# A graph-mixing and affinity kernel with its opening loads, mixing precision and weight products rearranged

## The edit

- SyncE loads adj and x tile 0 first, then the bias as one row, the other three x tiles, and then W_V and W_O; the loads of the second pair's x wait for the mixing of the first pair. W_lang is loaded in two halves, and the two gate scalars come last.
- The first pair is mixed with plain fp32 matmuls on unsplit operands: 8 matmuls in place of 16 fp32r passes. The bias row is spread over the partitions by a matmul.
- All four chunks of Wvo are made of fp32r passes, the first too; the last chunk comes behind the transposes of the first pair. Wvo stays in PSUM, and its high and low parts are taken from there.
- VectorE normalises two of the first pair's four tiles. GpSimd splits all of the second pair's x. The factor 2 on W_lang and W_grav is dropped, and the constants behind it are changed to fit.

```diff
-WARM_UPS = 7
+WARM_UPS = (7, 1)
...
+        bias_row = row_r
...
-        MIX = ((0, 1, 2, 3), (4, 5, 6, 7))
-        HT = ((0, 1, 2, 3), (4, 5, 6, 7))
-        WVO, LO_SUM = (4, 5, 6, 7), 3
+        MIX = ((4, 5, 6, 7), (4, 5, 6, 7))
+        HT = ((4, 5, 6, 7), (4, 5, 6, 7))
+        WVO, INEXACT, BIAS = (0, 1, 2, 3), 2, 3
         ZL, ZG = (0, 1, 2, 3), (4, 5, 6, 7)
...
             def load_wvo(v):
-                sp.dma_start(wv_raw[:, v], w_v_c[:, v]).then_inc(wvo_loaded[v], 16)
-                sp.dma_start(wo_raw[:, v], w_o_c[:, v]).then_inc(wvo_loaded[v], 16)
-            load_wvo(0)
+                sp.dma_start(wv_raw[:, v], w_v_c[:, v]).then_inc(wv_loaded[v], 16)
+                sp.dma_start(wo_raw[:, v], w_o_c[:, v]).then_inc(wo_loaded[v], 16)
+            def load_x0(t):
+                sp.dma_start(x_raw[:, t], x_pairs[0][:, t]).then_inc(x0_loaded[t], 16)
             sp.dma_start(mask[:], adj.rearrange("(j p) m -> p j m", p=P)).then_inc(adj_loaded, 16)
-            for t in range(T):
-                sp.dma_start(x_raw[:, t], x_pairs[0][:, t]).then_inc(x0_loaded[t], 16)
-            load_wvo(1)
-            sp.dma_start(bias_b[:], bias.broadcast_to([P, D])).then_inc(bias_loaded, 16)
+            load_x0(0)
+            sp.dma_start(bias_row[0:1, :], bias).then_inc(bias_loaded, 16)
+            for t in range(1, T):
+                load_x0(t)
+            for v in range(C):
+                load_wvo(v)
+            for b in range(PAIR):
+                sp.wait_ge(mix_ready, J * b + J)
+                sp.dma_start(x_raw[:, tiles_of(b)], x_pairs[1][:, tiles_of(b)]).then_inc(x1_loaded[b], 16)
+            for half in range(2):
+                sp.dma_start(wl_raw[:, 2 * half:2 * half + 2], w_lang_c[:, 2 * half:2 * half + 2]).then_inc(wl_loaded[half], 16)
+            for half in range(2):
+                sp.dma_start(wg_raw[half], w_grav_c[:, 2 * half:2 * half + 2]).then_inc(wg_loaded[half], 16)
             sp.dma_start(scal[:, 0:1], gate.broadcast_to([P, 1])).then_inc(gates_loaded, 16)
             sp.dma_start(scal[:, 1:2], log_sigma.broadcast_to([P, 1])).then_inc(gates_loaded, 16)
-            for v in range(2, C):
-                load_wvo(v)
-            sp.wait_ge(x0_split_even, PAIR)
-            sp.wait_ge(x0_split_odd, PAIR)
-            for b in range(PAIR):
-                sp.dma_start(x_raw[:, tiles_of(b)], x_pairs[1][:, tiles_of(b)]).then_inc(x1_loaded[b], 16)
-            sp.dma_start(wl_raw[:], w_lang_c).then_inc(wl_loaded, 16)
-            for half in range(2):
-                sp.dma_start(wg_raw[half], w_grav_c[:, 2 * half:2 * half + 2]).then_inc(wg_loaded, 16)
...
-            nc.gpsimd.memset(minus_half[:], -0.5)
-            nc.gpsimd.memset(sig[:], 1.0)
             nc.gpsimd.memset(ident[:], 0.0).then_inc(ident_made, 1)
             pool.wait_ge(ident_made, 1)
             nc.gpsimd.affine_select(out=ident[:], in_=ident[:], compare_op=ALU.not_equal, fill=1.0, base=0,
                                     pattern=[[0, J], [-1, P]], channel_multiplier=1).then_inc(ident_made, 1)
-            for t in (0, 2):
-                pool.wait_ge(x0_hi, t + 1)
-                lo(x_s[1][:, t], x_raw[:, t], x_s[0][:, t]).then_inc(x0_split_even, 1)
+            nc.gpsimd.memset(minus_half[:], -0.5)
+            nc.gpsimd.memset(sig[:], 1.0)
+            for v in (0, 1):
+                pool.wait_ge(wvo_in_hi, 2 * v + 1)
+                lo(wv_s[1][:, v], wv_raw[:, v], wv_s[0][:, v]).then_inc(wv_lo[v], 1)
+                pool.wait_ge(wvo_in_hi, 2 * v + 2)
+                lo(wo_s[1][:, v], wo_raw[:, v], wo_s[0][:, v]).then_inc(wo_lo[v], 1)
+            norm_factors(0, 0, 0, T)
+            for b in range(PAIR):
+                pool.wait_ge(x1_hi, b + 1)
+                lo(x_s[1][:, tiles_of(b)], x_raw[:, tiles_of(b)], x_s[0][:, tiles_of(b)]).then_inc(x1_split, 1)
             pool.wait_ge(mix_made, 1)
             nc.gpsimd.affine_select(out=mask[:], in_=mask[:], compare_op=ALU.not_equal, fill=0.0, base=0,
                                     pattern=[[P, J], [-1, N]], channel_multiplier=1).then_inc(mask_made, 1)
-            pool.wait_ge(wvo_in_hi, 3)
-            lo(wv_s[1][:, 2], wv_raw[:, 2], wv_s[0][:, 2]).then_inc(wv_lo[2], 1)
-            pool.wait_ge(wvo_in_hi, 4)
-            lo(wo_s[1][:, 2], wo_raw[:, 2], wo_s[0][:, 2]).then_inc(wo_lo[2], 1)
-            norm_factors(0, 0, 0, 2)
-            pool.wait_ge(wvo_in_hi, 5)
-            lo(wv_s[1][:, 3], wv_raw[:, 3], wv_s[0][:, 3]).then_inc(wv_lo[3], 1)
-            norm_factors(0, 1, 2, T)
-            pool.wait_ge(x1_hi, 1)
-            lo(x_s[1][:, tiles_of(0)], x_raw[:, tiles_of(0)], x_s[0][:, tiles_of(0)]).then_inc(x1_split, 1)
             for half in range(2):
                 pool.wait_ge(wg_hi, half + 1)
                 cs = slice(2 * half, 2 * half + 2)
                 lo(wg_s[1][:, cs], wg_raw[half], wg_s[0][:, cs]).then_inc(wg_split, 1)
-            for c in range(C):
-                pool.wait_ge(wvo_hi, c + 1)
-                lo(wvo_s[1][:, c], wvo_raw[:, c], wvo_s[0][:, c]).then_inc(wvo_split, 1)
-            norm_factors(0, 2, T, 2 * T)
+            norm_factors(0, 1, T, 2 * T)
...
+            def wvo_hi_of(c):
+                act.wait_ge(wvo_ready, c + 1)
+                hi(wvo_s[0][:, c], bank[WVO[c]][:]).then_inc(wvo_hi, 1)
...
-            for t in range(T):
-                act.wait_ge(x0_loaded[t], 16)
-                hi(x_s[0][:, t], x_raw[:, t]).then_inc(x0_hi, 1)
-            for v in range(1, C):
-                act.wait_ge(wvo_loaded[v], 32)
+            act.wait_ge(bias_spread, 1)
+            nc.scalar.copy(bias_b[:], bank[BIAS][:]).then_inc(bias_made, 1)
+            for v in range(C):
+                act.wait_ge(wv_loaded[v], 16)
                 hi(wv_s[0][:, v], wv_raw[:, v]).then_inc(wvo_in_hi, 1)
+                act.wait_ge(wo_loaded[v], 16)
                 hi(wo_s[0][:, v], wo_raw[:, v]).then_inc(wvo_in_hi, 1)
+            for t in (0, 1):
+                normalize(0, 1, 0, t, h[0], mixed).then_inc(h_ready, 1)
+            for b in range(PAIR):
+                act.wait_ge(x1_loaded[b], 16)
+                hi(x_s[0][:, tiles_of(b)], x_raw[:, tiles_of(b)]).then_inc(x1_hi, 1)
+            ht_his(0)
+            for half in range(2):
+                cs = slice(2 * half, 2 * half + 2)
+                act.wait_ge(wl_loaded[half], 16)
+                hi(wl_s[0][:, cs], wl_raw[:, cs]).then_inc(wl_hi, 1)
+                if half == 0:
+                    wvo_hi_of(0)
+            for c in range(1, C):
+                wvo_hi_of(c)
+            for half in range(2):
+                act.wait_ge(wg_loaded[half], 16)
+                hi(wg_s[0][:, 2 * half:2 * half + 2], wg_raw[half]).then_inc(wg_hi, 1)
             act.wait_ge(gates_loaded, 32)
             nc.scalar.activation(scal[:, 2:3], scal[:, 0:1], ACT.Exp, scale=-1.0).then_inc(gates_exp, 1)
             nc.scalar.activation(scal[:, 3:4], scal[:, 1:2], ACT.Exp).then_inc(gates_exp, 1)
-            act.wait_ge(mix_ready, T)
-            for b in range(PAIR):
-                act.wait_ge(x1_loaded[b], 16)
-                hi(x_s[0][:, tiles_of(b)], x_raw[:, tiles_of(b)]).then_inc(x1_hi, 1)
-            for t in (0, 1):
-                normalize(0, 1, 0, t, h[0], mixed).then_inc(h_ready, 1)
-            for t in (2, 3):
-                normalize(0, 2, 0, t, h[0], mixed).then_inc(h_ready, 1)
-            for c in range(C):
-                act.wait_ge(wvo_ready, c + 1)
-                act.wait_ge(wv_lo[C - 1], 1)
-                nc.scalar.copy(wvo_raw[:, c], bank[WVO[c]][:]).then_inc(wvo_saved, 1)
-            ht_his(0)
-            act.wait_ge(wg_loaded, 32)
-            for half in range(2):
-                nc.scalar.activation(wg_raw[half], wg_raw[half], ACT.Identity, scale=2.0).then_inc(wg_doubled, 1)
-            for half in range(2):
-                act.wait_ge(wg_doubled, half + 1)
-                hi(wg_s[0][:, 2 * half:2 * half + 2], wg_raw[half]).then_inc(wg_hi, 1)
-            for c in range(C):
-                act.wait_ge(wvo_saved, c + 1)
-                hi(wvo_s[0][:, c], wvo_raw[:, c]).then_inc(wvo_hi, 1)
...
-            act.wait_ge(wl_split, 1)
+            act.wait_ge(wl_split, C)
             for t in range(T):
-                normalize(0, 3, 1, t, h[1], mixed).then_inc(h_ready, 1)
+                normalize(0, 2, 1, t, h[1], mixed).then_inc(h_ready, 1)
...
+            def wl_lo(c):
+                dve.wait_ge(wl_hi, c // 2 + 1)
+                lo(wl_s[1][:, c], wl_raw[:, c], wl_s[0][:, c]).then_inc(wl_split, 1)
+            def wvo_lo(c):
+                dve.wait_ge(wvo_hi, c + 1)
+                lo(wvo_s[1][:, c], bank[WVO[c]][:], wvo_s[0][:, c]).then_inc(wvo_split, 1)
...
             nc.vector.tensor_copy(mix_s[0][:], mix_w[:]).then_inc(mix_made, 1)
             dve.wait_ge(mix_made, 3)
-            lo(mix_s[1][:], mix_w[:], mix_s[0][:]).then_inc(mix_made, 1)
-            dve.wait_ge(mix_made, 4)
```

(185 more changed lines are left out.)

## What the kernel has to compute

```python
x = layernorm(x + einsum('bnf,nm->bmf', x, adj * adj) + bias)      # x is 32 x 256 x 512
z_l, z_g, v = x @ W_lang.T, x @ W_grav.T, x @ W_V.T
zn = z_l / max(norm(z_l), 1e-8)
A_l = relu(zn @ zn.T) * not_eye
A_g = exp(-max(sq + sq.T - 2 * z_g @ z_g.T, 0) / (2 * sigma**2)) * not_eye
K_l, K_g = (A * adj / max(rowsum(A * adj), 1e-8) for A in (A_l, A_g))
K = sigmoid(gate) * K_l + (1 - sigmoid(gate)) * K_g
out = layernorm(x + (K @ v) @ W_O.T)
```

## Where the time went without the edit

| what | before |
|---|---|
| time, median of 3 runs (lowest, highest) | 144.76 us (142.41, 156.47) |
| span of the profiled execution, slowest core (lowest core) | 154.4 us (139.3) |
| span of core 0, at a mean granted clock of 0.997 | 140.0 us |
| TensorE busy on core 0, 0 to 35 us | 23.67 of 35 us |
| TensorE busy on core 0, 35 to 120 us | 85.00 of 85 us |
| VectorE, ScalarE, GpSimd busy on core 0, whole span | 87.03, 60.44, 39.94 us |
| DMA rate on core 0, 5 to 25 us | 226 to 306 GB/s in each stretch of 5 us |
| longest load to landing: W_grav, second half | 14.8 us |

### Its profile

The page is one execution under the profiler, slowest core; times in us unless marked ns, Lnnn a source line. Parts: engine busy times, 40 slices in busy tenths (PEclk is TensorE's granted clock), DMA queues, the critical chain, the costliest instruction groups (busy, mean ns, idle before and its releaser), DMA issues.

```text
span 154.4 us, 1801 instructions; the slowest of 8 cores (139.3 to 154.4 us)
## 1 busy us (share of the span) xinstructions
PE 142.5 (92%) x668; PEld 121.5 (79%) x668; DVE 86.6 (56%) x189; ACT 60.6 (39%) x104; POOL 39.8 (26%) x55
## 2 busy tenths in 40 slices
PE   7829996899999999999999999999999999999950
PEld 7316884888888889998888888888999888888950
DVE  0396998999411222362326167116245789678582
ACT  3152665997119211341233241126125321538520
POOL 2071789319980000200060000000003060013511
PEclk9996999699888888888888888888888888888885
DMA  4896999100000000000000000000000000000193
GB/s 137 220 302 206 250 345 250 61 0 2 0 0 2 4 0 0 0 0 0 0 4 0 0 0 0 0 0 4 0 0 0 0 6 0 2 0 0 51 353 140
DMA packets 5161, 9.03 MB, mean 58 GB/s; under 512 B 672, under 2 KB 928, under 8 KB 5152
## 3 DMA queue, kind: packets, MB, share of 16 engines
q1 hardware_dynamic: 5152, 8.92, 18.9%
HBM read 6.82 MB, written 2.10 MB: 58 GB/s over the span
## 4 chain that ended last, share of the span: by engine, by line
PE 78%; POOL 6%; DMA 5%; SPq 4%; DVE 2%; issue 1%; ACT 1%; POOLq 0%; ACTq 0%
PE bank L770 67%; DMA aff<-w_o_t 5%; PE bank L854 4%; PE bank L820 3%; PE bank L801 3%; POOL zl_t_lo L262 2%; POOL ln_rstd L271 2%; SPq L234 1%; SPq L228 1%; POOL ln_nmr L273 1%; POOL zg_t_lo L262 1%; SPq L229 1%; PE bank L848 1%; DVE last_stats L613 1%; ACT h L343 1%
## 5 line engine op out<-in xcount | busy, mean ns | idle before, releaser
L279 POOL TENSOR_TENSOR r_l<-guarded,minus_half 128x4 f32<-128x4 f32 x2 | 2.0, 1006 | 54.4 <-DVE guarded L541 54.4
L488 DVE SCALAR_TENSOR_TENSOR zg_t_lo<-zg_t_hi,bank 128x512 fp32r<-128x512 f32 x8 | 5.5, 688 | 18.1 <-ACT zg_t_hi L354 18.1
L485 DVE TENSOR_TENSOR v_lo<-bank,v_hi 128x512 fp32r<-128x512 f32 (+1 forms) x9 | 5.7, 629 | 13.2 <-ACT v_hi L338 13.2
L338 ACT ACTIVATE v_hi<-bank 128x512 fp32r<-128x512 f32 (+1 forms) x9 | 5.0, 550 | 19.9 <-PE bank L770 19.9
L488 DVE SCALAR_TENSOR_TENSOR zl_t_lo<-zl_t_hi,bank 128x512 fp32r<-128x512 f32 x8 | 5.5, 684 | 12.4 <-ACT zl_t_hi L354 12.4
L354 ACT ACTIVATE zl_t_hi<-bank 128x512 fp32r<-128x512 f32 x8 | 4.8, 598 | 16.6 <-PE bank L770 16.6
L354 ACT ACTIVATE zg_t_hi<-bank 128x512 fp32r<-128x512 f32 x8 | 4.8, 595 | 16.1 <-PE bank L770 16.1
L770 PE MATMUL bank<-zg_t_hi 128*128 128x256 f32 x32 | 8.7, 306 | 0.0
L770 PE MATMUL bank<-zl_t_lo,zl_t_hi 128*128 128x256 f32 x32 | 8.6, 304 | 0.0
L770 PE MATMUL bank<-zg_t_lo,zg_t_hi 128*128 128x256 f32 x32 | 8.6, 305 | 0.0
L770 PE MATMUL bank<-zl_t_hi 128*128 128x256 f32 x32 | 8.6, 304 | 0.0
(11 more groups left out here) (153 smaller groups left out, 425.0 us busy)
## 6 DMA issues: line engine op xcount, KB each, us to landing
y<-w_v SPq DMA_DIRECT2D x4, 256.0 KB, 7.1
aff<-w_o_t SPq DMA_DIRECT2D x4, 256.0 KB, 7.6
x_raw<-x SPq DMA_DIRECT2D x4, 256.0 KB, 6.0
x_raw<-x SPq DMA_DIRECT2D x2, 512.0 KB, 8.0
h<-w_lang_t SPq DMA_DIRECT2D x1, 1024.0 KB, 10.8
out<-y SPq DMA_DIRECT2D x1, 1024.0 KB, 4.8
out<-mixed SPq DMA_DIRECT2D x4, 256.0 KB, 3.0
k_nm<-w_grav_t SPq DMA_DIRECT2D x1, 512.0 KB, 12.6
```

The source lines that it names most:

```text
L338: return nc.scalar.activation(dst, src, ACT.Identity)
L485: return nc.vector.tensor_tensor(dst, src, hi_part.bitcast(F32), ALU.subtract)
L488: return nc.vector.scalar_tensor_tensor(dst, hi_part.bitcast(F32), -2.0, double, ALU.mult, ALU.add)
```

## A guess before measuring

The opening up to the first projection was taken to bound the kernel: mixing to 13.5 us, statistics 20.6, norm factors 23.2, normalising 25.0, then 2.0, 2.7 and 3.6 to 33.3, against 33.9 before; so 143.2 us, range 140.6 to 145.8.

## On the chip

The kernel now needs 1.9% more time.

| | time, us (runs) | kernel before, us (runs) | ratio, 95% interval |
|---|---|---|---|
| the change, first chip | 144.87, 144.64 to 145.45 (4) | 143.58, 142.32 to 156.47 (4) | 1.0186, 1.0148 to 1.0223 |
| the change, second chip | 144.96, 143.70 to 146.07 (13) | 145.17, 142.98 to 150.32 (23) | 1.0065, 1.0023 to 1.0106 |

A forecast was written before the change was run, and what follows sets the result against it.

The forecast's parts named there:

- the opening alone decides: Before the first projection: TensorE is busy without a gap from 35 to 120 us, so only moving that projection, at 33.92 us, counts.
- the wait for W_lang: Last wait before the first projection: W_lang lands at 26.53 us, splits take 7.4 us more; the change removes this wait.
- another chain moves in: Mixing, sums, norm factors, normalising, transposes, last Wvo chunk and second mixing now lead to the first projection, at 33.3 us.
- end of the plain matmuls: First pair's mixing: eight plain matmuls from 5.2 us, about 1.0 us each, end near 13.5 us.
- start of the sums: VectorE, behind the count of inexact weights: sums start near 15.0 us, 1.0 us later than before.
- end of the statistics: After the first mixing: sums and statistics take 5.6 us, to 20.6 us.
- norm factors done: After the statistics: norm factors, now one group, take 2.6 us, of which the power is 1.79, to 23.2 us.
- normalised tiles: Ahead of the transposes: normalising ends near 25.0 us, against 27.36 us before.
- first projection 33.3: End of the opening: the first projection comes at 33.3 us against 33.9 us, a gain of 0.6 us.
- From the transposes on: Up to the first projection: transposes 2.0 us, last Wvo chunk 2.7 us, second pair's mixing 3.6 us.
- The step that failed: End of the first mixing: a plain matmul is two records, about 1.0 us each, so eight end near 13.5 us.
- The rival named for a slower kernel: First mixing at 1.24 us a matmul, GpSimd's x1 splits behind: projection some 3 us later, 147.8 us; slower by over 2%: 0.12.

## Afterwards

### Why the prediction was close on half of the cores and wrong on the time

The main cause of the slower kernel: the change makes TensorE's first work the head of the chain, and puts a bias matmul of a single row there, behind which the clock stays at 1.2 GHz until 9.3 to 12.5 us on half of the cores or more. The eight plain matmuls of the first mixing run through that time. With that matmul over 128 rows in place of one, and nothing else altered but that its tile is zeroed ahead of the load, the kernel went from 144.96 to 143.67 us on one chip, and from 0.65% above the kernel before to 0.4% below it. That is about the gain that was forecast, though its interval (0.9905 to 1.0014) doesn't tell it from none. In the three profiles with one-row matmuls (two of the change, one of the kernel before with such matmuls added) the clock rose at 9.3 to 12.5 us on 18 of 24 cores; in the three with the 128-row matmul it rose by 6.9 us on 23 of 24.

Point by point:

- The forecast was 143.2 us, a gain of 0.6 us and no change by the measure of 2%. Measured were 144.87 us and a ratio of 1.0186 (1.0148 to 1.0223), and 1.0065 (1.0023 to 1.0106) on a second chip: slower on both, by ratios whose intervals don't hold 1. The time lies in the range; the direction was wrong.
- That the opening alone decides, since TensorE is busy without a gap behind it: right. From the first projection to the end it is 106.0 to 106.2 us on every core after the change, and 105.9 to 106.1 us on the cores of before at full clock.
- That the wait for W_lang, which landed at 26.53 us before, goes away and another chain moves in: right. It no longer stands in the chain of any of the eight cores.
- The terms, against the four cores whose clock rose by 5.1 us (core 0 as the example): end of the plain matmuls 13.5 us, measured 13.1; start of the sums 15.0, measured 14.8; end of the statistics 20.6, measured 20.3; norm factors done 23.2, measured 23.3; normalised tiles 25.0, measured 24.9; first projection 33.3, measured 33.8. The first agreement is in part luck: the matmuls were to start at 5.2 us and take 1.0 us each; they started near 6.2 us, behind the bias matmul and a warm-up (1.38 and 0.42 us), and took 0.86 us each. From the transposes on it took 8.9 us in place of the 8.3 forecast; 0.43 us of this is a wait for GpSimd's split of the second pair's x, which the sum put at no cost (the forecast had it only in the rival for a slower kernel).
- The step that failed is the end of the first mixing: "one is two records, about 1.0 us each, so they end near 13.5 us", taken from one core at its upper clock and applied to all eight. The bias matmul and the extra warm-up ahead of them were given neither a duration nor an effect. In their place the runs showed, on core 2 with its late clock, a bias matmul of 2.07 us, a warm-up of 0.80 us and plain matmuls of 1.05 us each as a mean. On cores 2, 5, 6 and 7 the mixing ended at 15.4 to 16.2 us, the transposes started at 26.5 to 27.2 us in place of 24.2 to 25.3, and the first projection at 35.1 to 36.8 us. The time of the kernel is that of its slowest core, so the cores that came near the forecast didn't count.
- On the slowest core, whose first projection starts 36.83 - 33.58 = 3.25 us behind that of core 0, three things add up. The mixing ended 3.1 us later, of which some 1 us is a late bias load (it landed at 5.43 us; TensorE idled from 4.46 us) and the rest the clock; 0.8 us of this came back, as VectorE's split of the mixing weights, 1.48 us on core 0, took 0.68 us where GpSimd was idle beside it. And the clock fell to 1.2 GHz from 27.4 to 30.8 us: from the transposes to the first projection it took 9.63 us in place of 8.68, 0.95 us. TensorE had been idle for 1.84 us before the transposes there, but for 1.82 us on core 0 too, where the clock stayed up, so the length of that gap alone doesn't explain the fall. In the kernel before, such a fall showed too, on core 6 (30.6 to 34.0 us), so it isn't new with the change. With matmuls put into that idle time, and the 128-row bias matmul, no core's clock fell to 1.2 GHz, where one of eight had fallen without them, and the total was not measurably lower.
- The rival named for a slower kernel, plain matmuls at 1.24 us each, had the right place and not the cause, as it said nothing of the matmul ahead of them. Measured on a core with a late clock is 8.41 / 8 = 1.05 us each, against 0.86 us (6.87 / 8) on core 0, behind a start 0.9 us later; a delay near its 3 us was reached on the slowest core alone.
- With 128-row matmuls ahead of the mixing the clock rose at 4.6 to 6.3 us on all eight cores; with the one-row matmul in the same place, which takes as long at 1.2 GHz and counts as busy in the profile just the same, it rose at 9.3 to 12.5 us on seven of eight. The Trainium skill, "TensorE: Matmul & The Clock Gate", Part 1, section "What's actually happening", says that TensorE's clock is gated by how busy the engine has been recently, and that the lower level is the default. If busy is what the profile counts as busy, the two should have risen alike; the trace agrees for the 128-row work and not for the one-row matmul, and the measurement decides.

What stays open: why the loss is 1.9% on the first chip and 0.7% on the second. The kernel before had its lowest time at 142.32 us on the one and 142.98 us on the other. On the second, the mean granted clock of its cores had a median of 0.966 over all runs, against 0.988 with the change, so it lost time of its own there; no trace of it was taken on that chip to show where. The first chip has four runs of each kernel only. No run was made with the bias load alone moved, so the share of its wait in the total isn't known. On one core (core 4 of the second profile of the change) the clock rose only at 12.45 us; nothing was tried on that.

### What to carry to other kernels

When a change moves TensorE's first real work to the head of the chain, price that work at both clock levels and on every core: the time is that of the core whose clock rises last. Put no one-row matmul between the warm-ups and that work: run it over all 128 rows with zeros below the first, or load the row by a broadcast, both of which brought the clock up by 7.3 us on every core that had no long wait. Be wary of a wait for a small load in that place: the three cores whose bias matmul waited 1.0 to 1.4 us in the profiles had late clocks, one of them with 128 rows; that the wait did it was not tested alone. Before trusting a printed clock of 1.00 at the start of a span, compare the durations of like matmuls: 0.80 us against 0.38 us for the same warm-up told it here.

### What the runs showed of the hardware that was not expected

- A one-row matmul and a 128-row matmul take the same time (2.07 and 2.08 us for 512 columns of plain fp32 at 1.2 GHz) but differ in what comes after: first rise of the clock at 9.3 to 12.5 us on seven cores of eight, against 4.55 to 6.33 us on all. Added to the kernel before, one-row matmuls moved the rise from 4.26 to 8.71 us to 9.4 to 12.2 us on seven cores, at no cost in time there.
- On one of the chips used, the four cores of die 0 fell to a granted clock of 0.8125 together, from about 18 to 27 us and again from about 40 to 48 us, while die 1 stayed at 1.00. With the 128-row bias matmul the windows of 20 to 25 us on core 0 and on core 4 read so (the column before the last two is the granted clock):

```profile
20.00:25.00 5.00, 2.86 (x11) 1.79 (x10) 3.64 (x8) 1.71 (x3) 2.63 (x4) 0.81 0.88 284
```

```profile
20.00:25.00 5.00, 2.71 (x12) 1.61 (x10) 3.72 (x8) 1.62 (x3) 2.64 (x4) 1.00 0.94 262
```

  The rest of the span behind the first projection was 107.0 to 107.1 us on die 0 and 106.0 to 106.2 us on die 1, so the second of these stretches, which lies in that rest, cost about 1 us. The level was seen elsewhere too: in the first profile of the kernel before, on another chip, cores 4 and 5 stood at 0.8125 from 39 us to beyond 150 us, and their spans were 154 us.
